# One clearing of all semaphores at the program's start in place of one for each set that is taken

**Profiler page.** The page is one execution under the profiler, slowest core; times in us unless marked ns, Lnnn a source line. Parts: engine busy times, 40 slices in busy tenths (PEclk is TensorE's granted clock), DMA queues, the critical chain, the costliest instruction groups (busy, mean ns, idle before and its releaser), DMA issues. The chain is left out here.

```text
span 5324.7 us, 143228 instructions
## 1 busy us (share of the span) xinstructions
PE 4725.8 (89%) x57103; PEld 3332.3 (63%) x57103; DVE 3697.1 (69%) x8589; ACT 2809.7 (53%) x6210; POOL 2813.0 (53%) x3349
## 2 busy tenths in 40 slices
PE   7699999999999999999999999975265999985996
PEld 3367676676666667676666667654253666654665
DVE  7777777777777777777777777747633676784443
ACT  2266666666666666666666666641011677752343
POOL 4477776777777777776777677721022433330000
PEclk9799999999999999999999999987577999997898
DMA  0211111111111111111110110000212000000012
GB/s 21 66 36 26 26 36 32 27 25 34 34 30 26 32 33 30 26 35 33 29 26 22 35 27 22 22 21 7 71 45 48 1 2 2 2 17 14 26 30 58
DMA packets 312164, 150.61 MB, mean 28 GB/s; under 512 B 146143, under 2 KB 301003, under 8 KB 311243
## 3 DMA queue, kind: packets, MB, share of 16 engines
q1 hardware_dynamic: 309451, 137.20, 10.7%
q0 software_dynamic: 2048, 4.20, 0.3%
HBM read 101.10 MB, written 27.41 MB: 24 GB/s over the span
## 5 line engine op out<-in xcount | busy, mean ns | idle before, releaser
L1450 POOL TENSOR_TENSOR loc_a<-loc_a,loc_b 128x512 f32<-128x512 f32 x768 | 978.4, 1274 | 599.7 <-DVE loc_b L1526 599.7
L1127 PE MATMUL psum<-loc_wqk,loc_xt 128*128 128x512 f32 x1536 | 836.3, 627 | 12.2 <-DVE loc_b L1526 5.8
L1195 PE MATMUL psum<-loc_m,xn_rows 128*128 128x128 f32 x6144 | 842.9, 280 | 3.8 <-DVE y_rows L1558 2.6
L1475 POOL TENSOR_TENSOR loc_a<-loc_a,loc_rn 128x512 f32<-128x512 f32 x768 | 786.0, 1046 | 0.1
L1195 PEld LDWEIGHTS psum<-loc_m,xn_rows 128*128 128x128 f32 x6144 | 744.9, 191 | 55.9 <-issue 35.9
L1319 ACT ACTIVATE loc_sq<-psum 128x512 f32<-128x512 f32 x768 | 456.3, 594 | 447.3 <-PE psum L1127 446.8
L1522 DVE TENSOR_TENSOR loc_a<-psum,loc_rope 128x512 f32<-128x512 f32 x768 | 524.2, 683 | 173.2 <-ACT loc_sq L1319 160.9
L1356 ACT COPY xn_rows<-psum 128x512 f32<-128x512 f32 x768 | 412.5, 589 | 329.9 <-PE psum L1183 327.6
L1482 POOL TENSOR_TENSOR xn_cols<-xn_cols,loc_rec 128x512 f32<-128x512 f32 x384 | 392.8, 1044 | 307.3 <-DVE loc_rec L1553 307.3
L1135 PEld LDWEIGHTS psum<-ident,loc_a 128*128 128x128 f32 x3072 | 347.1, 141 | 317.2 <-issue 306.6
L1526 DVE TENSOR_TENSOR loc_b<-psum,loc_rope 128x512 f32<-128x512 f32 x768 | 521.1, 679 | 0.0
(11 more groups left out here) (369 smaller groups left out, 8535.5 us busy)
## 6 DMA issues: line engine op xcount, KB each, us to landing
loc_x<-loc_shifted SPq DMA_DIRECT2D x192, 256.0 KB, 4.0
loc_shifted<-y_rows SPq DMA_DIRECT2D x144, 64.0 KB
loc_wqk<-in_L_ffn_Wqkv SPq DMA_DIRECT2D x24, 256.0 KB, 3.8
x_rows<-y_rows SPq DMA_DIRECT2D x96, 64.0 KB
x_rows<-y_rows SPq DMA_DIRECT2D x96, 63.5 KB
moe_w<-in_L_ffn_W SPq DMA_DIRECT2D x16, 256.0 KB, 4.5
l3a_qk<-l3a_rot SPq DMA_DIRECT2D x16, 256.0 KB, 2.1
grp_w<-in_L_ffn_W SPq DMA_DIRECT2D x16, 256.0 KB, 4.2
```

The costliest lines, as they stand in the source:

```text
L1127: nc.tensor.matmul(ring("p", i, unit), xt[:, b % 2, t * P:(t + 1) * P], wqk[:, unit * 512:(unit + 1) * 512], start=True, stop=True).then_i ...
L1195: last = nc.tensor.matmul(y_bank[:, 0:P], u[:, i % 2, h // 2, h % 2, :], m[:, h, :], start=(h == 0), stop=(h == HEADS - 1))
L1450: nc.gpsimd.tensor_tensor(part, part, b_[:, g % 2, :], ALU.add).then_inc(sem["added"], 1)
L1475: nc.gpsimd.tensor_tensor(part, part, rn[:, i % 2, 8 * unit:8 * unit + 8].rearrange("p (h e) -> p h e", e=1).to_broadcast([P, 8, DH]), ALU ...
```

**Starting point.**

| | before |
|---|---|
| time, median of 3 runs | 5319.9 us (5318.26 to 5327.02) |
| time of the profiled execution | 5326.46 us |
| its span | 5324.7 us |
| mean granted clock of TensorE | 0.943 |
| instructions | 143,228 |
| TensorE matmul busy | 4725.8 us (89%) |
| VectorE busy | 3697.1 us (69%) |
| ScalarE busy | 2809.7 us (53%) |
| GpSimd busy | 2813.0 us (53%) |
| DMA | 150.61 MB, mean 28 GB/s |

**Computes.**

```python
x = L0_attn_x
xn = _layernorm(x, axis=-1)
s = _L0_attn_ref(xn, ...)            # linear attention, running sums
g = _silu(_L0_ffn_ref(xn, ...))      # six layers of window attention and gated FFN
x = x + s * g
xn = _layernorm(x, axis=-1)
s = _L1_attn_ref(xn, ...)            # linear attention with rotary tables
g = _silu(_L1_ffn_ref(xn, ...))      # 8 experts, top-1 routing with a capacity
x = x + s * g
xn = _layernorm(x, axis=-1)
s = _L2_attn_ref(xn, ...)            # causal attention, 16 heads of 64
g = _silu(_L2_ffn_ref(xn, ...))      # light FFN, heavy FFN for 128 routed tokens
x = x + s * g
xn = _layernorm(x, axis=-1)
s = _L3_attn_ref(xn, ...)            # causal attention, 16 heads of 8
g = _silu(_L3_ffn_ref(xn, ...))      # 8 grouped FFNs
x = x + s * g
return x
```

**Modification.** Before, entering `signals` took the next semaphores, cleared them and ran a barrier. Afterwards `clear_all` takes 157 semaphores once, at the program's start, clears them, runs one barrier, and keeps their numbers in a list. Entering `signals` then takes numbers from that list, the first stretch of neighbouring numbers that is long enough, and issues nothing. The function that clears a set and runs a barrier when it is given back stays; the numbers go back to the list when the context ends.

```diff
+SEMAPHORES = 157
+FREE = []
+
+def clear_all(nc):
+    with ExitStack() as c:
+        FREE[:] = sorted(c.enter_context(nc.semaphore(f"any{i}")).num for i in range(SEMAPHORES))
+        clear(nc, FREE)
+
+def clear(nc, numbers):
+    starts = [n for n in numbers if n - 1 not in numbers]
+    for first in starts:
+        end = first
+        while end in numbers:
+            end += 1
+        nc.sync.sem_clear(range(first, end))
+    nc.all_engine_barrier(sem_only=True)
+
 @contextmanager
 def signals(nc, names):
     with ExitStack() as c:
-        s = [c.enter_context(nc.semaphore(n)) for n in names]
-
-        def zero():
-            numbers = sorted(x.num for x in s)
-            starts = [n for n in numbers if n - 1 not in numbers]
-            for first in starts:
-                end = first
-                while end in numbers:
-                    end += 1
-                nc.sync.sem_clear(range(first, end))
-            nc.all_engine_barrier(sem_only=True)
-
-        zero()
-        yield s, zero
+        n = len(names)
+        runs = [i for i in range(len(FREE) - n + 1) if FREE[i + n - 1] == FREE[i] + n - 1]
+        at = runs[0] if runs else 0
+        numbers = FREE[at:at + n]
+        del FREE[at:at + n]
+        s = [c.enter_context(nc.semaphore(name, num=k)) for name, k in zip(names, numbers)]
+
+        yield s, lambda: clear(nc, numbers)
+        FREE[:] = sorted(FREE + numbers)
...
         core = Core(nc, dram, ctx)
+        clear_all(nc)
         (core.rows_sent, *core.rows_taken), _ = ctx.enter_context(signals(nc, ["rows_sent"] + [f"rows_taken{g}" for g in range(NT // 4)]))
```

**Outcome.** About level: a run takes 0.43% less time than it did.

The changed kernel takes 5299.02 us (median of 6 runs, 5295.67 to 5303.35) against 5322.07 us for the kernel before (median of 6, 5318.26 to 5334.36): ratio 0.9957, 95% interval 0.9946 to 0.9967. That is 23 us less, with 18 to 29 us inside the interval. The forecast was 5305 us in a range of 5297 to 5315. The two profiled executions differ by more, 31 us: that of the changed kernel was the fastest of its six, and that of the kernel before lay 4.4 us above its median.

A forecast was written before the change was run, and what follows sets the result against it. Meetings of all engines between stages, with nothing computing beside them, were taken to bound the path. 42 x 0.35 = 14.7 us, up to 16.8, plus some clear pieces: 5319.9 - 15 = 5305 us, range 5297 to 5315.

The forecast's parts named there:

- the named terms: 42 meetings at 0.35 us, 14.7 us, up to 16.8 at 0.4, plus some of 19 extra clear pieces at 0.033.
- The meetings lie on the path to the end: Between stages: meetings of all engines stand one behind another with no arithmetic between, so the end waits on them.
- 43 sets taken, 42 meetings fewer: At stage openings: 89 meetings of two records each; the change takes away 43 and adds one.
- A clear with its meeting takes about 0.35 us, up to 0.4, so 42 of them give 14.7 to 16.8 us: At each taking of a set: price of one clear with its meeting, times 42, gives the saving.
- one row of three: Before the first attention's weight loads: three clears start at 34.0 to 34.7 us, giving about 0.35 us each with meeting.
- The extra pieces of clears come on top: At split sets: some of 19 extra pieces of clears, 0.033 us each, add to the saving.
- At some stage starts part of the saving may not arrive: At some starts an engine may wait for instructions or a load, not the meeting; no size given.
- Nothing else moves by more than scatter: The long middle stage keeps its instructions and waits; nothing there moves beyond earlier runs' scatter, 5318.3 to 5327.0 us.
- The strongest other way: Instruction fetch sets stage starts; long stage's rhythm worsens half a per cent of 3,300 us: about 5335 us; slower, chance 0.05.

**Why the prediction was right, and its gain a third too small.**

Main cause of the outcome: 42 meetings of all engines, one for each taking of a set of semaphores less the one added at the start, stood in the path between stages with nothing beside them, and are gone. With 43 of them put back, and no clears, the changed kernel took 5322.66 us, as long as the kernel before (ratio 1.0005); with five at each place, 5394.84 us. The changed kernel takes 5299.02 us.

The forecast gain of 15 us lies below the measured interval of 18 to 29. The time fell inside the forecast range, 2 us from its lower end, because that range allowed a gain of 23 us where the named terms give 17.4 at most; that part was luck.

- *The meetings lie on the path to the end.* Right. The gaps between stages shrank from 108.9 to 89.0 us, and with 215 meetings added they grew by 85.1 us of the 95.8 us that the time grew.
- *43 sets taken, 42 meetings fewer.* Right: 94 records of the meeting in place of 178.
- *A clear with its meeting takes about 0.35 us, up to 0.4, so 42 of them give 14.7 to 16.8 us.* The size is where this step missed, and by little. Where meetings went the gaps shrank by 17.4 us, of which 0.85 us is a transfer that landed sooner: 16.6 us, or 0.39 us for each, inside the forecast's own upper bound. The 0.35 us came from how closely meetings follow one another in one row of three. A row such as seven meetings before the last store gives 0.36 us too; at the start of the last combine it was 0.44 us for each meeting taken away and 0.62 us for each put back. Over all places, with 215 meetings put in, it was 0.40 us in the gaps. In the time, 43 meetings added 23.6 us (0.55 us each) and the next 172 added 72.2 us (0.42 us each).
- *The 23 us.* 16.6 us are meetings, 0.85 and 2.4 us are transfers that held stages for less time in the profile after, and some 3 us are not placed. The forecast had a term for the first alone.
- *The extra pieces of clears come on top.* No sign of it. With 43 clears beside 43 meetings the gaps were 110.1 us and the time 5321.24 us, without them 109.8 and 5322.66 us. The 19 pieces were not tested by themselves; at 33 ns each they would be 0.6 us.
- *At some stage starts part of the saving may not arrive.* It went the other way, if anything. In the causal attention the gaps shrank by 2.4 us at places where no meeting went, most of it one transfer whose issue held the sync engine for 2.35 us and not 3.7. That issue took 2.2 to 2.4 us in the four kernels with no meetings at the taking of that stage's sets or with five for each set, and 3.1 to 3.8 us in the four that have one for each. Why is not known.
- *The neighbouring numbers.* The forecast gave them nothing but the pieces of clears. With the allocator's old numbers and everything else changed the kernel took 5301.7 us, and with the new numbers but clear and meeting back at each taking 5321.24 us, so they bring nothing that stands out of the scatter.
- *Nothing else moves by more than scatter.* Right for the long window-attention stage (3354.95 us before, 3353.35 after in the profiled pair), whose start, though, came 0.85 us sooner by the transfer ahead of it. The forecast did not look at the fourth attention, which shows 380.2 and 369.4 us in that pair. Its length goes with the granted clock: 0.876 and 0.896. With six meetings just ahead of it, it took 373.3 us; with none of these and the other 37, 379.0 us. So in these profiles the meetings at its own start are not the reason. This touches the reading of the profiles, more than that of the times: the medians leave 3 us (23 less 19.8) for the clock and all else.
- *The strongest other way.* The forecast's rival was a rhythm of the long stage that is worse by half a per cent, some 16 us. It did not come in any of the profiles: that stage lasted 3351 to 3355 us in all eight.

The Trainium skill, page "TensorE: Matmul & The Clock Gate", section "What's actually happening", calls the number of matmuls that run at the slow clock at a kernel's start run-variable for one and the same kernel. No run here counts those. What the runs show of scatter agrees: 21 executions of the kernel before, taken together, had mean granted clocks of 0.941 to 0.944 and took 5315.3 to 5334.3 us, and the six of the changed kernel had 0.943 to 0.947, the fastest at the highest.

What stays open is whether meetings lengthen the fourth attention at all. It lasted 369 to 385 us in eight profiles of the same instructions, one of each kernel: 374 us or less with none or six of the meetings, 379 us or more in the other five. But the profiled executions of four of these five lay 3 to 8 us above their kernel's median time, and those of the three short ones at or below it, so scatter between executions explains them as well. The kernel with 215 meetings does not fit that: 382.2 us in an execution 3.6 us below its median, and its median lies 10.7 us further above the changed kernel than its gaps do. For the others that remainder is 0.6 to 3.3 us. So a few microseconds of the 23 can be an effect of the moment at which the attention starts; more profiles of one kernel would settle it, and were not taken.

**What to carry to other kernels.**

Where stages are short beside their number, count the barriers between the last arithmetic of one stage and the first of the next; here each cost about 0.4 us of the end time, and half of them only cleared semaphores that the give-back had already left at zero. Take the barrier away to gain, not the clear beside it, which added 0.3 us in 43 places. Price such a term from many places or by multiplying it (with five at each place the gaps grew by 0.40 us for each), and split a pair of profiles into gaps and work before laying the whole difference to the change: here a third of the profiled 31 us was one stage at a better granted clock. Look also at where each profiled execution lies among the runs of its kernel: here one was the fastest of six and the other above its median.

**What the runs showed of the hardware.**

- A meeting of all five engines costs 0.36 us in a row of seven, 0.39 us on the mean of the 42 that went and 0.40 us on the mean of 215, though its own records are 17 to 51 ns long. The Trainium skill, page "Runtime: NRT & Kernel Launch", section "The ~15µs preamble/postamble breakdown", has about 355 ns for the serpentine of the launch's own barrier over five engines; the 0.36 us before the last store lies at that figure.
- A range clear of 157 semaphores took 294 ns against 33 ns for the median one, and 43 short ones ahead of their meetings made the gaps 0.3 us longer (110.1 against 109.8).
- One transfer's issue on the sync engine took between 2.2 and 3.8 us in eight kernels that issue the same transfers in the same order.
- A transfer of 1.5 MB from on-chip memory landed 6.7 us after its issue in one profile and 5.8 or 5.9 us after it in the seven others.
